# Attention with its first-pass score pairs in two-bank tiles, one maximum per pair, and scores spread between the pairs

**Profile.** The page is one execution under the profiler, slowest core; times in us unless marked ns, Lnnn a source line. Parts: engine busy times, 40 slices in busy tenths (PEclk is TensorE's granted clock), DMA queues, the critical chain, the costliest instruction groups (busy, mean ns, idle before and its releaser), DMA issues. The chain is left out here.

```text
span 2336.1 us, 31646 instructions; the slowest of 8 cores (2316.5 to 2336.1 us)
## 1 busy us (share of the span) xinstructions
PE 1997.1 (85%) x11010; PEld 1208.9 (52%) x11010; DVE 1555.4 (67%) x3292; ACT 1014.6 (43%) x1550; POOL 808.2 (35%) x892
## 2 busy tenths in 40 slices
PE   6898838999999999996756999999859998438868
PEld 5787722222222222222645988898747777312246
DVE  5897638999999999992672444444437776436533
ACT  3454514777777677775531222222123321106720
POOL 3457864233221111100352333334335541256210
PEclk9999857999999999998777999999959999658979
DMA  4024643122211211202432010100040000233110
GB/s 122 1 73 124 169 129 94 50 67 72 69 42 48 59 39 39 53 1 62 156 140 83 21 42 22 42 21 28 11 129 27 24 19 12 82 117 103 51 39 9
DMA packets 116722, 145.47 MB, mean 62 GB/s; under 512 B 22516, under 2 KB 91380, under 8 KB 115926
## 3 DMA queue, kind: packets, MB, share of 16 engines
q1 hardware_dynamic: 92982, 106.66, 15.3%
q0 software_dynamic: 23584, 36.80, 5.6%
HBM read 94.02 MB, written 49.03 MB: 61 GB/s over the span
## 5 line engine op out<-in xcount | busy, mean ns | idle before, releaser
L1211 DVE TENSOR_REDUCE f_fa_pm<-f_fa_ring 128x1 f32<-128x512 f32 x1152 | 731.7, 683 | 73.1 <-PE f_fa_ring L1290 63.5
L1181 ACT ACTIVATE f_fa_probs<-f_fa_score 128x1024 f32<-128x1024 f32 (+1 forms) x640 | 566.3, 938 | 322.0 <-PE f_fa_score L1310 321.4
L1310 PE MATMUL f_fa_score<-f_fa_qs,f_fa_ks 98*128 98x512 bf16 (+1 forms) x1152 | 311.0, 386 | 26.0 <-DMA f_fa_qs<-f_fa_neg 14.4
L1290 PE MATMUL f_fa_ring<-f_fa_ks,f_fa_qs 64*128 64x512 bf16 x1152 | 276.1, 403 | 57.9 <-DMA f_fa_qs<-ffn_qk 56.2
L1323 PE MATMUL f_fa_acc<-f_fa_probs,f_fa_va 128*32 128x512 f32 (+1 forms) x2560 | 316.8, 567 | 1.0 <-ACT f_fa_probs L1181 1.0
L1290 PEld LDWEIGHTS f_fa_ring<-f_fa_ks,f_fa_qs 64*128 64x128 bf16 x1152 | 67.2, 93 | 393.8 <-DVE f_fa_pm L1211 274.0
L1124 POOL COPY f_fa_va<-f_fa_values 128x256 f32<-128x256 f32 x40 | 15.8, 395 | 499.9 <-PE f_fa_acc L1323 473.7
L1310 PEld LDWEIGHTS f_fa_score<-f_fa_qs,f_fa_ks 98*128 98x128 bf16 (+1 forms) x1152 | 89.9, 98 | 173.9 <-issue 67.6
L1863 POOL TENSOR_TENSOR fe_hl<-fe_v,fe_hh 128x384 fp32r<-128x384 f32 x88 | 88.8, 1015 | 102.3 <-ACT fe_hh L1902 102.2
L1944 DVE SCALAR_TENSOR_TENSOR fe_acc<-fe_ex,fe_row,fe_acc 128x256 f32<-128x256 f32 x132 | 63.9, 484 | 87.0 <-PE fe_ex L2019 83.3
L2709 POOL TENSOR_TENSOR ra_prod<-ra_q 128x1024 f32<-128x1024 f32 x32 | 73.0, 2281 | 98.0 <-ACT ra_q L2750 97.5
(11 more groups left out here) (448 smaller groups left out, 4457.2 us busy)
## 6 DMA issues: line engine op xcount, KB each, us to landing
ffn_qk<-fr_parts SPq DMA_DIRECT2D x96, 128.0 KB, 2.3
f_fa_ks<-ffn_qk SPq DMA_DIRECT2D x80, 128.0 KB
f_fa_raw<-w POOLq DMA_DIRECT2D x20, 512.0 KB, 6.4
fe_row<-sorted_rows SPq DMA_DIRECT2D x11, 780.0 KB, 4.5
f_fa_qs<-ffn_qk SPq DMA_DIRECT2D x128, 64.0 KB
f_fa_ks<-ffn_qk POOLq DMA_DIRECT2D x160, 32.0 KB, 3.0
f_fa_values<-ffn_values SPq DMA_DIRECT2D x5, 1024.0 KB, 12.4
fr_x<-x SPq DMA_DIRECT2D x8, 512.0 KB, 9.7
```

What stands on the lines that cost most here:

```text
L1181: nc.scalar.activation(probs[(2 * k + h) % 4][:, :], score[h][:, :], ACT.Exp, scale=SCALE).then_inc(exp_done, 1)
L1211: nc.vector.tensor_reduce(pm[:, j % 2, j // 4, j // 2 % 2:j // 2 % 2 + 1], bank(x)[:, :], AX.X, ALU.max).then_inc(ring_read, 1)
L1290: nc.tensor.matmul(bank(x)[:, :], qs[u % NB][rows, h, p * P:(p + 1) * P], ks[u % NB][rows, h, half * G:(half + 1) * G], start=True, stop=T ...
L1310: mm = nc.tensor.matmul(score[h][:, q:q + G], ks[u % NB][rows, h, k * P:(k + 1) * P], qs[u % NB][rows, h, q:q + G], start=True, stop=True)
```

**Starting point.**

- time, median of 3: 2340.56 us
- the profiled execution: 2337.89 us, span 2336.1 us (the slowest of the cores)
- granted TensorE clock, mean of the span: 0.908
- busy: TensorE, VectorE, ScalarE: 1997.1, 1555.4, 1014.6 us
- maxima of the first pass, L1211: 1152, mean 683 ns, 731.7 us in all
- exponentials, L1181: 640, 566.3 us in all; idle before them 322.0 us, 321.4 for scores
- scores, L1310: 1152 matmuls; idle before them 26.0 us, 14.4 for the maxima's rows
- first-pass pairs, L1290: 1152 matmuls; idle before them 57.9 us, 56.2 for the loads
- one unit of 1024 queries: from 807.29 to 1053.93 us, eleven units (starts of L1333), 22.42 us each; clock 1.00

**Reference program.**

```python
x = x + linear_attention(layernorm(x))
x = x + ffn(layernorm(x))
x = x + relative_attention(layernorm(x))
x = x + ffn(layernorm(x))

# inside ffn
attn = einsum('bhqd,bhkd->bhqk', q, k) / sqrt(16)
attn = softmax(attn, axis=-1)
sa = einsum('bhqk,bhkd->bhqd', attn, v)
```

**Change tried.** Each pair of the first pass now writes the two banks of one tile, [128, 2, 512], and one maximum reads both banks and gives two columns. The ring has two such tiles in place of three banks. The two score tiles of two banks become three of one bank each; each score matmul has its own tile, its own wait and its own exponential of 512 columns. TensorE issues two scores, a pair, a score, a pair, a score, and the products; with 512 queries two scores, a pair, the products. At the start of the phase the keys of unit 0 are loaded first on the SyncE queue and its queries on the ScalarE queue; the identity, the values and the other units follow, and the loads from unit 2 on, with the second block of values, come behind the rows of unit 0's maxima.

```diff
-    FIRSTS = 4 * QT
+    FIRSTS = 2 * QT
     PER_STEP, LEAD = FIRSTS // KT, 3
+    QC = query_tokens // G
+    NS = 2 * QC
...
-        ring = [ps(f"ring{i}", [P, G]) for i in range(3)]
-        score = [ps(f"score{i}", [P, query_tokens]) for i in range(2)]
+        ring = [ps(f"ring{i}", [P, 2, G]) for i in range(2)]
+        score = [ps(f"score{i}", [P, G]) for i in range(3)]
...
+        def load_keys(eng, u):
+            for h in range(2):
+                two = qk_d[1, 2 * u + h, 0:2].rearrange("(o b) d t -> o (b d) t", o=1)
+                eng.dma_start(ks[u % NB][MAIN[h]:MAIN[h] + 64, h], two.broadcast_to([2, 2 * DH, T])).then_inc(loaded[u % NB], 16)
+
+        def load_queries(eng, u):
+            for h in range(2):
+                for part in range(2):
+                    eng.dma_start(qs[u % NB][MAIN[h] + 32 * part:MAIN[h] + 32 * part + 32, h],
+                                  qk_d[0, 2 * u + h, part:part + 1, :, 0:query_tokens].broadcast_to([2, DH, query_tokens])
+                                  ).then_inc(loaded[u % NB], 16)
...
             load(0)
-            for b in range(NV):
+            sp.dma_start(ident[:, :], w["ident"]).then_inc(ident_in, 16)
+            load_values(0)
+            load(1)
+            max_rows(0)
+            for b in range(1, NV):
                 load_values(b)
-            for u in range(1, 3):
-                load(u)
-            max_rows(0)
-            for u in range(3, NB):
+            for u in range(2, NB):
                 load(u)
...
             load_rest(1)
-            load_piece(0)
-            load_piece(1)
             values(1)
             for i in range(2, NB):
                 set_rows(i)
+                values(i)
+
+            pool.wait_ge(rows_in[0], 64)
+            for i in range(2, NB):
                 load_rest(i)
-                values(i)
+            load_piece(0)
+            load_piece(1)
...
-                for h in range(2):
-                    n = u * KT + k
-
-                    act.wait_ge(score_made, 2 * n + h + 1)
-                    if n >= 2:
-                        act.wait_ge(pv_done, n - 1)
-                    nc.scalar.activation(probs[(2 * k + h) % 4][:, :], score[h][:, :], ACT.Exp,
+                for i in range(NS):
+                    h, c = divmod(i, QC)
+                    step = u * KT + k
+                    n = step * NS + i
+
+                    act.wait_ge(score_made, n + 1)
+                    if step >= 2:
+                        act.wait_ge(pv_done, step - 1)
+                    nc.scalar.activation(probs[(2 * k + h) % 4][:, c * G:(c + 1) * G], score[n % 3][:, :], ACT.Exp,
                                          scale=SCALE).then_inc(exp_done, 1)
...
+            load_queries(act, 0)
...
-                nc.vector.tensor_reduce(pm[:, j % 2, j // 4, j // 2 % 2:j // 2 % 2 + 1], bank(x)[:, :], AX.X,
+                nc.vector.tensor_reduce(pm[:, :, j // 2, j % 2:j % 2 + 1], bank(x)[:, :, :], AX.X,
                                         ALU.max).then_inc(ring_read, 1)
...
-                if place[x] >= 3:
-                    pe.wait_ge(ring_read, place[x] - 2)
+                if place[x] >= 2:
+                    pe.wait_ge(ring_read, place[x] - 1)
...
-                rows = slice(MAIN[h], MAIN[h] + 4 * DH)
-                nc.tensor.matmul(bank(x)[:, :], qs[u % NB][rows, h, p * P:(p + 1) * P], ks[u % NB][rows, h, half * G:(half + 1) * G],
-                                 start=True, stop=True).then_inc(ring_made, 1)
+                for h in range(2):
+                    rows = slice(MAIN[h], MAIN[h] + 4 * DH)
+                    mm = nc.tensor.matmul(bank(x)[:, h], qs[u % NB][rows, h, p * P:(p + 1) * P],
+                                          ks[u % NB][rows, h, half * G:(half + 1) * G], start=True, stop=True)
+                mm.then_inc(ring_made, 1)
...
-                if n:
-
-                    pe.wait_ge(exp_done, 2 * (n - 1) + h + 1)
-                for q in range(0, query_tokens, G):
-                    mm = nc.tensor.matmul(score[h][:, q:q + G], ks[u % NB][rows, h, k * P:(k + 1) * P],
-                                          qs[u % NB][rows, h, q:q + G], start=True, stop=True)
-                mm.then_inc(score_made, 1)
+                if n >= 3:
+
+                    pe.wait_ge(exp_done, n - 2)
+                nc.tensor.matmul(score[n % 3][:, :], ks[u % NB][rows, h, k * P:(k + 1) * P],
+                                 qs[u % NB][rows, h, c * G:(c + 1) * G], start=True, stop=True).then_inc(score_made, 1)
...
-                    for x in ahead[:2]:
-                        first_pass(x)
                     second_pass(u, k, 0)
                     second_pass(u, k, 1)
-                    for x in ahead[2:]:
-                        first_pass(x)
+                    for i in range(PER_STEP):
+                        first_pass(ahead[i]) if i < len(ahead) else None
+                        if 2 + i < NS:
+                            second_pass(u, k, 2 + i)
```

More of the change, by code:

```diff
@@ L1037, in bank, with one @@
         def bank(x):
-            return ring[place[x] % 3]
+            return ring[place[x] % 2]
+        def one(x):
+            return bank(x)[:, 0]
+        def load_keys(eng, u):
[8 more added lines that the diff above has]
+                                  ).then_inc(loaded[u % NB], 16)
         @block.sync
         def _(sp):
-            sp.dma_start(ident[:, :], w["ident"]).then_inc(ident_in, 16)
             def load(u):
+                if u == 0:
+                    load_keys(sp, 0)
+                    return
                 if u >= NB:
-                    sp.wait_ge(score_made, (u - NB + 1) * 2 * KT)
-                q, k, at = qs[u % NB], ks[u % NB], u % NB
-                for h in range(2):
[L1050 to L1055, removed]
+                    sp.wait_ge(score_made, (u - NB + 1) * NS * KT)
+                load_keys(sp, u)
+                load_queries(sp, u)
             def load_values(b):
@@ L1132, in load_rest @@
                 if u >= NB:
-                    pool.wait_ge(score_made, (u - NB + 1) * 2 * KT)
+                    pool.wait_ge(score_made, (u - NB + 1) * NS * KT)
                 q, k, at = qs[u % NB], ks[u % NB], u % NB
@@ L1227, in negatives @@
                     dve.wait_ge(rows_in[(u - 1) % NB], ((u - 1) // NB + 1) * 64)
-                nc.vector.tensor_scalar(neg[:, 0], bank(x)[0:2 * QT, 0:P], -1.0, None, ALU.mult).then_inc(neg_ready, 1)
+                nc.vector.tensor_scalar(neg[:, 0], one(x)[0:2 * QT, 0:P], -1.0, None, ALU.mult).then_inc(neg_ready, 1)
                 dve.wait_ge(neg_ready, u + 1)
-                nc.vector.scalar_tensor_tensor(out=neg[:, 1], in0=bank(x)[0:2 * QT, 0:P], scalar=-1.0,
+                nc.vector.scalar_tensor_tensor(out=neg[:, 1], in0=one(x)[0:2 * QT, 0:P], scalar=-1.0,
                                                in1=neg[:, 0], op0=ALU.mult, op1=ALU.subtract).then_inc(ring_read, 1)
@@ L1238, in divide @@
                 dve.wait_ge(ring_read, place[x])
-                out = bank(x)[:, 0:HQ].rearrange("p (j s c) -> p j s c", j=JT, s=4)
+                out = one(x)[:, 0:HQ].rearrange("p (j s c) -> p j s c", j=JT, s=4)
                 link(nc.vector.reciprocal(rsum[:, :].rearrange("p (j s) -> p j s", s=4), out[:, :, :, DH]))
@@ L1272, in _ @@
         def _(pe):
-            pe.wait_ge(ident_in, 16)
             def free(x):
-                if place[x] >= 3:
-                    pe.wait_ge(ring_read, place[x] - 2)
+                if place[x] >= 2:
+                    pe.wait_ge(ring_read, place[x] - 1)
             def first_pass(x):
                 _, u, j = x
-                p, half, h = j // 4, j // 2 % 2, j % 2
+                p, half = divmod(j, 2)
                 if j == 0:
@@ L1288, in first_pass, with second_pass @@
                 free(x)
-                rows = slice(MAIN[h], MAIN[h] + 4 * DH)
-                nc.tensor.matmul(bank(x)[:, :], qs[u % NB][rows, h, p * P:(p + 1) * P], ks[u % NB][rows, h, half * G:(half + 1) * G],
-                                 start=True, stop=True).then_inc(ring_made, 1)
+                for h in range(2):
[3 more added lines that the diff above has]
+                mm.then_inc(ring_made, 1)
             def turn_maxima(u):
                 x = ("maxima", u)
+                if u == 0:
+                    pe.wait_ge(ident_in, 16)
                 pe.wait_ge(mx_ready, u + 1)
                 free(x)
-                nc.tensor.transpose(bank(x)[0:2 * QT, 0:P], mx[:, :], ident[:, :]).then_inc(ring_made, 1)
-            def second_pass(u, k, h):
-                n = u * KT + k
+                nc.tensor.transpose(one(x)[0:2 * QT, 0:P], mx[:, :], ident[:, :]).then_inc(ring_made, 1)
+            def second_pass(u, k, i):
+                h, c = divmod(i, QC)
+                n = (u * KT + k) * NS + i
                 rows = slice(*ROWS[h])
-                if k == 0 and h == 0:
+                if k == 0 and i == 0:
```

(14 more changed lines are left out.)

**Predicted.** The prediction took TensorE to set the pace in the long phase: 2340.6 us, plus 28 for longer steps, minus about 16 net gain at the phase starts, gives 2353 us, range 2305 to 2370.

**Effect.** Change in run time: +1.9%.

The changed kernel takes 2384.32 us (median of 10 runs) where the kernel before takes 2341.62 us beside it: a ratio of 1.0188, with a 95% interval of 1.0167 to 1.0208, some 43 us slower. The profiled execution took 2377.71 us, with a span of 2375.9 us on its slowest core. Some runs of either kernel are several per cent longer, with a lower granted clock on half of the cores, and the ratios leave these out, so they are not exactly quotients of the medians.

What follows compares the result with a forecast made beforehand.

Steps and rivals of the forecast that it cites:

- TensorE sets the pace, and a faster VectorE brings nothing: Long phase: TensorE's regular step takes 2.61 us without idle time, VectorE's maxima 2.40; the wide maximum shortens the faster engine.
- each change of group costs TensorE 0.10 us: TensorE's step in the long phase: six groups in place of four add 0.20 us, from 2.61 to 2.82.
- the longer step costs 28 us in 31 units: Long phase: a unit of 1024 queries takes 23.3 us in place of 22.42, some 28 us over 31 units.
- the units of 512 queries keep their steps of 1.43 us: Short phase: two scores still stand in one group, so steps stay near 1.43 us.
- unit 0's loads come 7 us sooner in the long phase and 3 in the short one: Phase starts: keys first and queries on another queue bring 7 us in the long phase, 3 in the short.
- the rows of the maxima come some 4 us sooner in each phase, and only a small part of the gain is given back behind the next loads: Phase starts: fewer loads ahead bring the rows some 4 us sooner; part returns when unit 1's rows queue behind three loads.

**Why the prediction was right in its direction and wrong in its size.**

The forecast was 2353 us, 12 us slower; measured were 2384.32, 43 us slower and above the range of 2305 to 2370. The loss has two causes of about the same size. One is TensorE's step with six groups of matmuls: with the scores put back into two groups of two the kernel took 2364.46 us, 20 less. The other is the new order of the loads at the start of both phases (the long one of 32 units, the short one of 8): with the old order alone put back it took 2366.67 us, 18 less. With both put back, and only the two-bank tiles, the wide maxima and the one-bank scores kept, it took 2344.71 us, 0.41% above the kernel before, where the change is 1.88%.

**That TensorE sets the pace, and a faster VectorE brings nothing: right.** The wide maximum takes 1.14 us (16 in 18.19 us), as estimated, and VectorE then waits: 170.3 us before the maxima, where TensorE's step has no room. With the groups and the loads put back and the wide maxima kept, the kernel took 2344.71 us beside 2336.34 for the kernel before: no gain.

**That each change of group costs TensorE 0.10 us: right.** A group here is a run of matmuls of one kind, pairs, scores or products; the change cuts a step into six of them in place of four. The step was forecast at 2.82 us and measured at 2.82, with the lone scores at 0.32 us as the pairs. With the scores in twos, and nothing else changed, it was 2.61 again. The Trainium skill, "TensorEngine Tiling (Array Packing)", section "Key Properties", has it that changing the tiling mode drains TensorE. This trace fits it: a pair, on 64 rows for each matmul, and a lone score, on all rows, took 0.32 us each where one more score in a group takes 0.22. That a drain is what takes the 0.10 us, no run here shows.

**That the longer step costs 28 us in 31 units: nearly.** The 31 units behind the first took 707.4 us against 683.0, so 24.4. The unit was forecast at 23.3 us and took 23.17, which is eight steps of 2.82, 0.49 for the result and 0.12 for the maxima, and no more. In the kernel before, eight steps of 2.61 with 0.59 and 0.12 make 21.6, and the unit took 22.42: about 0.8 us of waits for VectorE, which the longer step hides. That is why putting the groups back gave 20 us and not the 50 that 0.21 us a step promise: the waits came back, and the unit took 22.52 us, or 22.65 in the first eleven.

**That the units of 512 queries keep their steps of 1.43 us: right, but the unit does not.** A regular one took 13.5 us in place of 12.9, with the old order of the loads as well. The scores now stand ahead of the pair in a step, and the first scores of a unit wait 1.3 to 1.4 us in place of 0.4 to 0.5; that the order is the reason was not tested.

**That unit 0's loads come 7 us sooner in the long phase and 3 in the short one: wrong.** The first pair came 19.7 us after the phase's first load, before 19.3; in the short phase 14.6, before 14.0. With only this part of the new start kept it came after 18.9 us, with the whole old start after 18.0, and the times were alike (2363.52 and 2366.67 us, ratios of 1.0104 and 1.0109 to the kernel before). Which transfer held it back the trace does not say beyond the queries' load. The Trainium skill, "DMA: Bandwidth & Descriptors", section "Issuing engines are not separate DMA queues", has it that transfers started by ScalarE, SyncE or GpSimd run on the same 16 DMA engines, so starting them from several saves only time to issue; the trace agrees as far as it goes, with the pair no earlier.

**That the rows of the maxima come some 4 us sooner in each phase, and only a small part of the gain is given back behind the next loads: this step failed, and it is the error of the sum.** The first scores came 6.8 and 8.5 us sooner, 15.3 in all where loads and rows together were to bring 18. But the forecast took off only some 2 us for what comes behind, and that term measured 37.5: from the first scores on, the start of the long phase took 56.2 us in place of 32.2 and the short phase 128.3 in place of 114.8 (with the old order of the loads put back, 34.1 and 114.2). So the start as a whole took 101.4 us instead of 84.2, and the short phase 157.6 instead of 152.5: 22 us lost where 16 were to be gained.

The loads of units 2 to 4 and the first pieces of a later stage's weights, put off to let unit 0 through, met unit 1's needs. ScalarE, which splits these pieces, waited 11.0 and 17.6 us for the first one, with every later exponential behind it. With the pieces alone moved early the wait turned up elsewhere, 5.6 and 12.3 us in the long phase and 17.8 in the short one, and the time was still 2374.91 us. There the rows of unit 1's maxima, ready at 2133.85 us in the short phase, were issued 11 us later, behind loads for units 2 to 4 on SyncE's queue, and the scores that need them came another 9 us on. With all these later loads put back, and unit 0's own new order kept, the kernel took 2363.52 us. The prediction named this queue and priced it too low. In the trace of before, twelve such loads behind the rows of unit 0's maxima took 21 us to issue, so 18 would take some 32, an estimate from that row; after the change they took 37, with a block of values among them.

**What to carry to other kernels.**

When TensorE has no idle time, count the changes between kinds of matmul in its inner step: spreading work to fill another engine's gaps can cost more than the gaps. A first unit brought forward is worth what the second unit does not then lose, so follow what is put off to the moment when it is needed, on every queue, before counting a gain; a small transfer on the critical path should not be issued behind bulk loads for later units. And when a slower step is made faster again, look for the waits that it hid.

**What the hardware showed that was not expected.**

Two pairs in a row make one group. With the scores put back into groups of two, four matmuls on 64 rows took 0.54 us to the next start, where two separate pairs take 0.32 each. So the extra 0.10 us go with the change of kind, not with the pair.

Issuing a transfer is not of one price: at the start of the long phase two key loads took 1.11 us of SyncE at 363.32 us, and two more took 8.46 us at 370.20.

A stall is paid for twice. Behind the 10.75 us in which TensorE waited for an exponential at the changed kernel's start, its timeline reads:

```profile
383.82 0.61 PE L1331 MATMUL f_fa_score<-f_fa_qs,f_fa_ks 128*128 128x512 bf16 x1 [10.75 <-ACT f_fa_probs L1199]
384.36 1.94 PE L1343 MATMUL f_fa_acc<-f_fa_probs,f_fa_va 128*32 128x512 f32 x8
386.23 1.04 PE L1331 MATMUL f_fa_score<-f_fa_qs,f_fa_ks 98*128 98x512 bf16 x2
387.19 0.61 PE L1308 MATMUL f_fa_ring<-f_fa_ks,f_fa_qs 64*128 64x512 bf16 x2
```

The products take 1.87 us to the next start, not 1.00, and two scores 0.96, not 0.54: TensorE runs at the lower of its two levels, 1.2 in place of 2.4 GHz, for some 9 us after the idle time (granted clock 0.51 of full speed from 383.8 to 393.0 us). From the first score to unit 0's result the mean granted clock was 0.73 of full speed, where it was 0.87 before the change.
